# A vision tower on one core: a fifth joined tile in the tail, merged gates, last scatters in the second part, and a new hand-laid order

## The chip, the cores and the metric

One core of a Trainium2 chip runs the whole kernel. TensorE (PE, with its weight loads as PEld), VectorE (DVE), ScalarE (ACT), GpSimd (POOL) and SyncE (SP) each work through their own list of instructions in order and meet at semaphores; DMAs are issued by SyncE, ScalarE and GpSimd. The time is device microseconds for one execution. The kernel before takes 898.16 us, the median of three runs (897.67 to 900.53).

## What is computed

64 images of 64 x 64 x 3 become 16 patches of 768 numbers and one class token each: 64 sequences of 17 tokens, width 256, all in float32. Two layers with residual connections follow:

```python
h = patches(x) @ W;  h = concat([cls, h])
h = h + attention16(layernorm(h))                       # 16 heads of 16
h = h + block(layernorm(h))                             # rope, causal attention, then 8 experts of 256 x 256, top 2
h = h + gated_linear_attention(layernorm(h))            # 4 memories, top 2, capacity 9, and a shared one
h = h + moe(layernorm(h))                               # below
def moe(x):
    w, idx = top2(softmax(x @ Wr))                      # 8 experts, 256 -> 512 -> 256
    routed = sum(w * ((silu(x @ Wg[e]) * (x @ Wu[e])) @ Wd[e]) for e in idx)
    return routed + (silu(x @ Sg) * (x @ Su)) @ Sd      # the shared expert
```

In the third line the memories' attention is gated by silu(x @ w_g), and x @ w_gate picks the two memories.

## The kernel before

**Two parts.** The first part takes the tokens through everything up to the routing of the last expert layer. The second (`expert_phase`, a block of its own; the change of blocks is called the seam here) runs that layer: first tiles of the shared expert, then 24 tiles of 128 rows that were sorted by expert. Each engine enters the second part only when all have ended the first.

**The first part** works on groups of 7 sequences, 119 tokens, on partitions. There are ten groups, in pairs; the last holds one sequence, 17 tokens. Group (u, i) uses buffer set u of 0 and 1. Its work is written as generators, one set per engine, in four pieces: `begin` (patch product, first norm, queries, keys and values), `front` (both attentions, the first experts, their norms), `back` (the gated linear attention) and `route` (logits of the last layer, the place of each row, and the scatter of the rows into a table in HBM). Every `yield` cuts a piece into steps.

**The order** is laid out by hand. `PLACES` gives each step of each piece a number, per engine, and `weave` merges pieces by these numbers into one list. A middle stage weaves back and begin of one group with the front of the next and the first group's route (`all_groups`); there are eight, about 64 us each. Then comes the stage before the tail (the back of group (0, 4) with the front of the small last group), and then the tail: the back and route of the last group, with `shared`, which runs the shared expert on the first `TAIL_TILES` = 4 whole groups ("joined tiles"). A joined tile has three steps on TensorE: `gated` (two times four products for silu's input), `upped` and `downed`. Between them ScalarE computes the sigmoid from Abs, Exp, Ln and another Exp, and VectorE subtracts, multiplies twice and adds the result to the kept rows.

**TensorE's list in a middle stage before** (B back, F front, R route, b begin): F scores (2 steps), B turn, B gate and gate rows, B shared queries and keys, B shared values, F turn of the first half of the probabilities, B count, F turn of the second half, F value product of the first half, B gather, F value product of the second half, B turn of the one-hot, F output projection, B gate weights (z), and so on to F last expert product, b turn, b queries and keys, b values. **In the tail before:** gated0, upped0, gated1, B turn, B gates, B queries and keys, B values, B count, B gather, B one-hot turn, B z, B memory products, downed0, B memory values (2), B exponents 1, upped1, B exponents (4), gated2, B pair products (6), B memory output, downed1, B output, upped2, gated3, B turn, downed2, B projection, upped3, R turn, R gate, R count, downed3.

**Names and lines that the steps touch.** `gate_product` (L476) multiplies with 96 columns, `FILL_G`, though only 4 or 8 are used; `rows_product` (L483) has 256. In `back` TensorE runs both, for `w_gate1` into bank 0 and for `w_g` into bank 1, with the semaphores `gate["b"]` and `g_prod`. VectorE copies the logits (L1298) and picks the two memories; ScalarE takes the softmax (L852) and copies the gate rows (L930). In `front` VectorE reduces four blocks of scores (L1204), ScalarE exponentiates each (L884), TensorE turns them (L564), sums them (L573) and multiplies with the values (L580); ScalarE takes the reciprocal (L894), VectorE applies it (L1212), TensorE projects (L483). In GpSimd's `route` (L1106) the wait for the row numbers comes first, then the copy of the transposed rows into `xT_all` (L1109), then two indirect DMAs (L1112). In the second part `SHARED` = 5 tiles of 122 or 123 tokens cover the 612 tokens that the tail left; TensorE's products there are L1553 (gate and up) and L1581 (down), those of the routed tiles L1546 and L1573. SyncE first stores all kept rows (ten DMAs), waits for the tables and for all scatters, and loads rows (L1514). GpSimd waits for the ten stores and then adds each tile's result to the output in HBM (L1677, L1679).

Of the kernel before, what the change touches and what calls it, by code (L numbers as in the profile page):

```python
# [22 lines left out]
E = 256  # L23
KC = E // 128
# [3 lines left out]
TOK = SEQS * S  # L28
# [26 lines left out]
def pair_blocks(parts, at):  # L55
# [35 lines left out]
    "l1": [("w_gate1", KC * MEM), ("w_g", KC * E), ("wq", KC * 128), ("wks", KC * 128), ("wvs", KC * E),  # L91
# [13 lines left out]
TAIL_TILES = 4  # L105
# [4 lines left out]
def view(ap, off, *dims):  # L110
# [9 lines left out]
        "begin_first": (165.5, 414, 568.8, 641, 701.5),  # L120
        "front_first": (-440.7, -354.8, -310.1, -260.6, -258.5, -159, -132.9, -109, -77.5, -65.7, -61.1, -5, 20.8, 24.3, 51.7,
                        62.2, 117.2, 160.3, 204, 213.9, 231.6, 247.6, 270.2, 270.2, 309.9, 387.2),
        "back": (-258.9, -258.9, -258.9, -249.8, -233.7, -181.3, -128, -101.8, -30.8, -14.1, 15, 36, 36.6, 39, 41.4,
                 65, 108.8, 118.8, 124, 124, 142.4, 153.1, 196.7, 213.4, 239.1, 259.3),
        "begin": (339.6, 474.3, 523.5, 555.1, 747.1),
        "front": (-516.4, -308.9, -234.9, -226.4, -185, -159.9, -122.1, -20.5, 16.1, 27.5, 41.6, 79.5, 91.3, 161.1,
                  198.9, 220.4, 221.2, 234.4, 278.7, 279.9, 284.8, 311.2, 340.5, 375.7, 402.9, 440.3),
        "route": (298.7, 319.7, 392.8),
        "back_mid": (-271.6, -204, -181.9, -178.8, -176.2, -116.4, -73.1, -57.9, -47.5, 22.8, 67.4, 70.2, 70.2, 70.2, 75.1,
                     87.3, 113.9, 129.5, 150.7, 152.8, 164.9, 166.6, 215.3, 230.5, 246.8, 255.1),  # L130
        "front_last": (-584.8, -530.6, -220.5, -176.9, -138.1, -125.6, -68.2, -34.3, 56.3, 62.9, 100.5, 135.7, 135.7, 223.2,
                       234.7, 234.8, 237, 237, 242.9, 248.4, 261.7, 323, 350.3, 457.1, 516, 537.6),
        "route_mid": (286.5, 295.4, 409.9),
        "back_last": (-108.2, -108.2, -95, -88.8, -76.3, -71.9, -62, -59.3, -59.3, -49.3, -42.9, -39.5, -36.2, -33.1, -32.4,
                      -20.4, -6.3, -6.3, -6.2, -5.8, -5.2, -3.8, -1.2, 23.9, 52.5, 56),
        "route_last": (87, 117, 165.4),
        "shared": (-121.4, -121.4, -121.4, -54.4, -37.3, -8.1, 9.9, 43.2, 47.9, 54.9, 66.8, 166.7),
    },
    "act": {
        "begin_first": (111.9, 191.1),  # L140
        "front_first": (-465.8, -443.4, -443.4, -326.3, -287.8, -233.6, -221.3, -184.1, -120.8, -103.8, -90.6, -89.6, -78.6,
                        -74.5, -74.5, -73.8, -72.9, 9.8),
        "back": (-217.1, -210.2, -204.5, -166, -154.9, -154.9, -72.9, -1.5, 28.5, 29.4, 58.3, 58.3, 58.5, 60.5, 89.9,
                 89.9, 102.8, 120.9, 131.6),
        "begin": (224.3, 402.6),
        "front": (-494.3, -214.1, -195.6, -191.8, -175.1, -98.9, 37, 66, 92.8, 105, 105, 111, 115.9, 124.8, 130.9, 137,
                  160.3, 179.6),
        "route": (165.2, 171.6),
        "back_mid": (-377.8, -339.4, -296.4, -252.7, -243.7, -202.4, -193.8, -172.7, -148.9, -148.9, -133.4, -111.3,
                     -104.8, -89.1, -89.1, -89.1, -89.1, -80.2, 23.1),  # L150
        "front_last": (-494.7, -394, -306.4, -287.6, -258.8, -242, -145.8, -130.5, -87.8, -86.9, -80.4, -46.4, -20.9, -6.6,
                       -3.6, 7.6, 85.7, 221.8),
        "route_mid": (39.1, 93.9),
# [1747 lines left out]
```

## Time and profile before

| | |
|---|---|
| median of three runs | 898.16 us (897.67 to 900.53) |
| the profiled execution's own time | 899.32 us |
| its span, first to last instruction | 897.5 us |
| mean granted TensorE clock | 0.95 of full speed |
| busy: PE, DVE, ACT, POOL | 784.5, 517.7, 363.6, 209.4 us |

The profile is of one execution. In its timeline each line gives start, duration, engine, line of the kernel and operation, with outputs before the arrow and inputs behind it, and in brackets how long the engine was idle before, and what released it. A float32 matmul stands as two records. Duration sums of overlapping records exceed the time that passes: for a group of matmuls the distance to the next group's start is its price. The windows give, for a stretch, the busy time of each engine and the share of TensorE's full clock that was granted.

### The profile page before, as it was taken

To read this page: it belongs to the slowest core of one execution; us is meant where nothing else is said; L and a number is where in the kernel's file an instruction comes from. 1 tells how busy PE (TensorE), PEld (TensorE's weight loads), DVE (VectorE), ACT (ScalarE), POOL (GpSimd) and SP (SyncE) were. 2 spreads that over 40 slices of the span, in tenths; PEclk is the share of its full clock that TensorE was granted. 3 is DMA by queue.
4 is the path that set the end of the run, shared out by engine and by line. 5 is a ranking of instruction groups with operands and counts; after the bars stand their busy time and mean duration, and the time that the engine had idled before them with its cause. 6 is when DMAs were issued, how large, how long until landed. Compare 5 with 4: busy or idle time off the path is not lost. (4 is left out here: it accounts for less than half of the span.)

```text
span 897.5 us, 16676 instructions
## 1 busy us (share of the span) xinstructions
PE 784.5 (87%) x6338; PEld 570.1 (64%) x6338; DVE 517.7 (58%) x1623; ACT 363.6 (41%) x1001; POOL 209.4 (23%) x249
## 2 busy tenths in 40 slices
PE   4778988988988988989979889889779789999996
PEld 3556766766756756757757657656457587666664
DVE  1347567566576576685685684674564545444442
ACT  1334524524514515515416325324234245555553
POOL 2001312312312222222222213124122101222222
PEclk8799998999999999998999989989899989999999
DMA  9990000001000001000010000020046152222210
GB/s 366 337 285 1 1 2 12 2 1 45 1 1 13 1 7 39 2 12 2 1 38 8 1 12 1 2 82 2 1 175 281 50 152 40 44 45 48 45 24 1
DMA packets 23904, 49.01 MB, mean 55 GB/s; under 512 B 3677, under 2 KB 20353, under 8 KB 22289
## 3 DMA queue, kind: packets, MB, share of 16 engines
q1 hardware_dynamic: 17584, 41.23, 13.0%
q0 software_dynamic: 6096, 5.14, 3.9%
q10 hardware_dynamic: 144, 1.57, 0.5%
q8 instruction: 51, 0.84, 0.4%
q14 instruction: 29, 0.23, 0.1%
HBM read 31.97 MB, written 16.87 MB: 54 GB/s over the span
## 5 line engine op out<-in xcount | busy, mean ns | idle before, releaser
L1546 PE MATMUL ps<-arena,xsT 128*128 x192 | 90.3, 593 | 0.0
L483 PE MATMUL ps<-arena,xT 128*119 128x256 f32 (+1 forms) x240 | 72.8, 430 | 19.6 <-DVE xT L1212 16.0
L1046 POOL TENSOR_TENSOR rstd<-ve,roots 119x1 f32<-119x1 f32 (+1 forms) x60 | 34.8, 580 | 235.4 <-DVE ve L1131 235.2
L600 PE MATMUL ps<-arena,xT 128*119 128x512 f32 (+1 forms) x160 | 77.7, 611 | 0.0
L847 ACT ACTIVATE xT<-ps 128x238 f32<-128x238 f32 x70 | 26.0, 371 | 101.6 <-PE ps L467 101.5
L483 PEld LDWEIGHTS ps<-arena,xT 128*119 128x119 f32 (+1 forms) x240 | 41.7, 195 | 33.3 <-DVE xT L1212 20.6
L1679 POOL DMA_INDIRECT out_dram<-y,row_no x24 | 37.2, 1550 | 102.5 <-ACT y L1646 102.5
L884 ACT ACTIVATE arena<-ps,mxh 119x119 f32<-119x119 f32 x160 | 43.0, 384 | 26.2 <-DVE mxh L1204 26.1
L884 ACT ACTIVATE area<-ps,mxh 119x119 f32<-119x119 f32 (+1 forms) x160 | 40.3, 354 | 32.3 <-DVE mxh L1204 32.3
L1204 DVE TENSOR_REDUCE mxh<-ps 119x4 f32<-119x476 f32 (+1 forms) x80 | 45.5, 604 | 12.8 <-PE ps L554 12.5
L1546 PEld LDWEIGHTS ps<-arena,xsT 128*128 128x128 f32 x192 | 34.7, 191 | 24.2 <-issue 22.9
L496 PE MATMUL ps<-xT,arena 128*128 128x119 f32 (+1 forms) x320 | 43.5, 292 | 6.1 <-ACT xT L847 6.1
L496 PEld LDWEIGHTS ps<-xT,arena 128*128 128x128 f32 x320 | 40.3, 204 | 13.2 <-ACT xT L847 12.6
L1573 PEld LDWEIGHTS ps<-arena,hmT 128*128 128x128 f32 x192 | 36.5, 190 | 15.6 <-issue 12.0
L1573 PE MATMUL ps<-arena,hmT 128*128 x192 | 45.5, 380 | 0.8 <-ACT hmT L1637 0.8
L600 PEld LDWEIGHTS ps<-arena,xT 128*119 128x119 f32 (+1 forms) x160 | 26.1, 177 | 27.9 <-issue 26.8
L1728 DVE SCALAR_TENSOR_TENSOR ex<-ps,ex 128x512 f32<-128x512 f32 (+2 forms) x29 | 19.9, 688 | 30.9 <-ACT ex L1628 30.9
L1621 ACT ACTIVATE ex<-ps 128x512 f32<-128x512 f32 (+2 forms) x29 | 17.2, 594 | 47.4 <-PE ps L1546 30.0
L508 PE MATMUL ps<-arena 128*119 128x256 f32 x120 | 30.1, 405 | 6.8 <-DMA arena<-in_patches 6.8
L1100 POOL TENSOR_TENSOR rs<-mse,roots 119x4 f32<-119x4 f32 (+1 forms) x10 | 10.3, 1033 | 101.1 <-DVE mse L1374 101.1
L1733 DVE TENSOR_TENSOR ex<-ex,ps 128x512 f32<-128x512 f32 (+2 forms) x29 | 19.9, 685 | 20.1 <-ACT ex L1633 20.1
L476 PE MATMUL ps<-arena,xT 128*119 128x96 f32 (+1 forms) x120 | 20.9, 304 | 11.4 <-ACT xT L847 11.4
(320 smaller groups left out, 1772.9 us busy)
## 6 DMA issues: line engine op xcount, KB each, us to landing
arena<-in_experts SPq DMA_DIRECT2D x8, 1536.0 KB, 10.2
expert_rows<-blank_row SPq DMA_DIRECT2D x8, 1170.0 KB, 12.6
arena<-in_l SPq DMA_DIRECT2D x1, 3882.0 KB, 27.1
arena<-in_patches SPq DMA_DIRECT2D x10, 357.0 KB, 3.5
xs<-expert_rows SPq DMA_DIRECT2D x24, 130.0 KB, 2.1
arena<-in_l SPq DMA_DIRECT2D x1, 2789.0 KB, 12.5
arena<-in_l0f SPq DMA_DIRECT2D x1, 2700.0 KB, 18.4
arena<-in_experts ACTq DMA_DIRECT2D x1, 1536.0 KB, 7.4
```

Source lines behind the costliest of these rows:

```text
L476: last = mm(PS[u][:tk, 0, 0:FILL_G], xT[u][:, (at + c) * TOK:(at + c) * TOK + tk], view(C[w], c * n, [1, FILL_G]), start=(c == 0), stop=(c ...
L483: last = mm(PS[u][:tk, bank, 0:n], xT[u][:, (at + c) * TOK:(at + c) * TOK + tk], w[:, c * n:(c + 1) * n], start=(c == 0), stop=(c == KC - 1))
L496: last = mm(PS[u][:, j // 2, (j % 2) * TOK:(j % 2) * TOK + tk], w, xT[u][:, (2 * k + c) * TOK:(2 * k + c) * TOK + tk], start=(c == 0), sto ...
L508: last = mm(PS[u][:TOK, 2, 0:E], xp[u][:, c * TOK:(c + 1) * TOK], C["w_tok"][:, c * E:(c + 1) * E], start=(c == 0), stop=(c == FC - 1))
L600: last = mm(PS[u][:tk, 1 + j % 3, :], xT[u][:, c * TOK:c * TOK + tk], C["w_exp0"][:, c * NE0 * E + j * 512:c * NE0 * E + (j + 1) * 512], s ...
L847: return A(xT[u][:, to * TOK:(to + 2) * TOK], PS[u][:, bank, 0:2 * TOK], ACT.Copy)
L884: last = A(dA[u][:tk, hd * TOK:hd * TOK + tk], PS[u][:tk, hd // 4, (hd % 4) * TOK:(hd % 4) * TOK + tk], ACT.Exp, scale=-1.0, bias=mxh[u][: ...
L1046: G.tensor_tensor(rstd[u][:tk, :], ve[u][:tk, :], roots[:tk, 0:1], ALU.pow).then_inc(rstd_ready[half], 1)
L1204: V.tensor_reduce(mxh[u][:tk, 4 * b:4 * b + 4], view(PS[u][:tk, b, :], 0, [TOK, 4], [1, tk]), AX.X, ALU.min).then_inc(maxed, 1)
L1546: last = mm(PS[u][:, 1 + p, :], xsT[u][:, c * 128:(c + 1) * 128], view(arena[:], e_at + (p * KC + c) * FF, [1, FF]), start=(c == 0), stop= ...
L1573: last = mm(PS[u][:, 0, 256:512], hmT[u][:, c * 128:(c + 1) * 128], view(arena[:], e_at + 2 * KC * FF + c * E, [1, E]), start=(c == 0), st ...
L1679: G.indirect_dma_start(out_d, bass.IndirectOffsetOnAxis(row_no[:, j:j + 1], 0), y[t % 2][:], None, bounds_check=B * S - 1, oob_is_err=Fals ...
```

## The change

- `TAIL_TILES` goes from 4 to 5. The tail runs a fifth joined tile (three more steps on TensorE, two on ScalarE, three on VectorE); the second part has 493 tokens of the shared expert left, four tiles of 123 or 124.
- The weights `w_g` and `w_gate1` become one array `w_gg` of 260 columns; one `rows_product` writes all into bank 1 and signals `gate["b"]`. The product of 96 columns goes, and so does `g_prod`; ScalarE's copy of the gate rows waits for `gate["b"]`.
- GpSimd's `route` copies into `xT_all` as soon as the transposed rows are copied, and only then waits for the row numbers. For the last group it returns after the copy; its two scatters are issued at the head of GpSimd's list in the second part.
- All numbers of `PLACES` are new. On TensorE, middle stage: F turns of both halves come directly behind B queries and keys; B values and B count follow; then both F value products, B gather, B one-hot turn. At the end b turn moves ahead of F bias and F last expert product. On VectorE F reduces its fourth block before B routes; on ScalarE the copy of the gate rows comes behind the fourth exponential. In the stage before the tail B output turn and B projection move ahead of F's third turn and gate, on VectorE the back's gating ahead of the front's residual, and on GpSimd R copy and scatters behind the last two roots.
- TensorE's tail after: gated0, upped0, gated1, B turn, B gates, downed0, B queries and keys, B values, B count, upped1, B gather, B one-hot turn, B z, B memory products, B memory values (2), B exponents (5), gated2, B pair products (6), B memory output, B output, downed1, B turn, B projection, upped2, R turn, gated3, R gate, downed2, R count, upped3, gated4, downed3, upped4, downed4.

The diff, without the 130 lines of numbers in `PLACES` but for one pair:

```diff
-TAIL_TILES = 4
+TAIL_TILES = 5
...
-        "shared": (-121.4, -121.4, -121.4, -54.4, -37.3, -8.1, 9.9, 43.2, 47.9, 54.9, 66.8, 166.7),
+        "shared": (-129.8, -127.4, -125.3, -118.2, -44.3, -21.5, 13.3, 55.5, 110, 155, 171.3, 178.4, 179.1, 259.3, 273.2),
...
                 pe.wait_ge(turn_copied["b"], nth(i, 0, TB, u))
-                gate_product(u, tk, "w_gate1", MEM).then_inc(gate["b"], 1)
-                rows_product(u, tk, 1, C["w_g"], E).then_inc(g_prod, 1)
+                rows_product(u, tk, 1, C["w_gg"], E + MEM).then_inc(gate["b"], 1)
...
-                act.wait_ge(g_prod, nth(i, 0, 1, u))
+                act.wait_ge(gate["b"], nth(i, 0, 2, u))
                 A(gs[u][:tk, :], PS[u][:tk, 1, 0:E], ACT.Copy).then_inc(g_copied, 1)
...
             def route(u, i):
                 tk = tokens(u, i)
                 yield
+                pool.wait_ge(turn_copied["b"], nth(i, 2, TB, u))
+                G.tensor_copy(view(xT_all[:], (2 * i + u) * TOK, [GROUPS * TOK, KC], [1, TOK]),
+                              view(xT[u][:], 2 * TOK, [TOK, KC], [1, TOK])).then_inc(x_kept[u], 1)
+                if (u, i) == (1, PAIRS - 1):
+                    return
                 pool.wait_ge(cleared, (NE1 + 1) * 16)
                 pool.wait_ge(placed_rows[u], i + 2)
-                G.tensor_copy(view(xT_all[:], (2 * i + u) * TOK, [GROUPS * TOK, KC], [1, TOK]),
-                              view(xT[u][:], 2 * TOK, [TOK, KC], [1, TOK])).then_inc(x_kept[u], 1)
                 for j in (0, 1):
...
-                mark(V.tensor_copy(lg4[u][:tk, 0:MEM], PS[u][:tk, 0, 0:MEM]))
+                mark(V.tensor_copy(lg4[u][:tk, 0:MEM], PS[u][:tk, 1, E:E + MEM]))
...
     @block.gpsimd
     def _(pool):
         G = nc.gpsimd
+        pool.wait_ge(placed_last, PAIRS + 1)
+        for j in (0, 1):
+            G.indirect_dma_start(xs_d, bass.IndirectOffsetOnAxis(row_last[:LAST_TOK, j:j + 1], 0), xn_last[:LAST_TOK, :],
+                                 None).then_inc(scattered[1], 16)
         pool.wait_ge(out_stored, GROUPS * 16)
```

## Rows read from the trace of the kernel before

**Rows 1.** The page, part 1: busy us (share of the span) and instructions.

```profile
PE 784.5 (87%) x6338; PEld 570.1 (64%) x6338; DVE 517.7 (58%) x1623; ACT 363.6 (41%) x1001; POOL 209.4 (23%) x249
```

**Rows 2.** Windows: stretch, its length, busy us per engine, granted clock, DMA, GB/s.

```profile
315.93:379.50 63.57, 56.32 (x544) 41.66 (x544) 43.05 (x142) 26.07 (x81) 16.03 (x20) 1.00 0.06 17
591.85:656.67 64.82, 53.77 (x533) 34.76 (x531) 37.19 (x136) 21.35 (x81) 16.44 (x20) 0.87 0.08 29
656.67:721.27 64.60, 50.38 (x413) 40.50 (x412) 31.52 (x102) 20.65 (x48) 15.28 (x17) 0.92 0.44 176
721.27:748.10 26.83, 26.79 (x195) 25.87 (x196) 12.96 (x32) 13.23 (x23) 2.67 (x3) 0.93 0.52 141
748.10:897.50 149.40, 141.77 (x535) 88.61 (x533) 68.45 (x166) 80.98 (x146) 38.86 (x26) 0.99 0.22 34
```

**Rows 3.** Timeline, TensorE, shared tiles of the second part.

```profile
721.32 9.12 PE L1553 MATMUL ps<-xT_all,arena 128*128 128x122 f32 x64 [6.20 <-PEq L1449]
730.27 1.89 PE L1581 MATMUL ps<-arena,hm 128*122 128x256 f32 x8
732.00 3.73 PE L1553 MATMUL ps<-xT_all,arena 128*128 128x123 f32 x32
735.56 1.89 PE L1581 MATMUL ps<-arena,hm 128*122 128x256 f32 x8
```

**Rows 4.** Timeline, TensorE, middle stage: start, us, line, operation, [idle <-releaser].

```profile
340.27 0.42 PE L467 MATMUL ps<-pack_route,xn_row 119*128 119x119 f32 x2 [2.09 <-DVE xn_row L1135]
341.31 0.63 PE L476 MATMUL ps<-arena,xT 128*119 128x96 f32 x4 [0.61 <-ACT xT L847]
341.77 1.05 PE L483 MATMUL ps<-arena,xT 128*119 128x256 f32 x4
...
349.15 0.62 PE L573 MATMUL ps<-area,arena 119*32 119x119 f32 x16
...
351.20 1.12 PE L483 MATMUL ps<-arena,xT 128*119 128x256 f32 x4 [0.67 <-DVE xT L1212]
```

**Rows 5.** Timeline, the same stretch, VectorE and ScalarE.

```profile
341.97 0.16 DVE L1298 COPY lg<-ps 119x4 f32<-119x4 f32 x1 [0.63 <-PE ps L476]
...
344.43 0.65 DVE L1204 TENSOR_REDUCE mxh<-ps 119x4 f32<-119x476 f32 x1
345.11 1.11 ACT L884 ACTIVATE area<-ps,mxh 119x119 f32<-119x119 f32 x4 [0.87 <-DVE mxh L1204]
...
349.83 0.37 ACT L894 ACTIVATE rdenT<-ps 128x238 f32<-128x238 f32 x1 [0.95 <-PE ps L573]
```

**Rows 6.** Timeline around the seam: the last scatter, and SyncE's row loads.

```profile
717.07 1.07 POOL L1112 DMA_INDIRECT expert_rows<-xn_row,row_u  x1 [0.30 <-issue]
...
730.57 3.88 SPq L1514 DMA_DIRECT2D xs<-expert_rows  x3
```

**Rows 7.** Timeline, TensorE, the tail.

```profile
668.72 1.13 PE L642 MATMUL ps<-area,xn_row 17*128 17x256 f32 x4 [1.37 <-DVE area L1326]
...
671.94 1.98 PE L658 MATMUL ps<-gate_weights,area 128*64 128x128 f32 x16 [2.02 <-ACT combineT L946]
...
713.12 1.99 PE L807 MATMUL ps<-arena,v_padded 128*119 128x256 f32 x8
```

**Rows 8.** DMA issues: operation, count, median us to landing.

```profile
expert_rows<-xn_row,row_u POOLq DMA_INDIRECT x20, 3.4
```

**Rows 9.** Timeline, TensorE, end of the stage before the tail.

```profile
641.28 0.39 PE L467 MATMUL ps<-pack_route,xa 17*128 17x17 f32 x2 [2.98 <-DVE xa L1143]
...
643.42 2.06 PE L483 MATMUL ps<-arena,xT 128*119 128x256 f32 x4
...
654.85 1.89 PE L600 MATMUL ps<-arena,xT 128*17 128x512 f32 x4
```

**Rows 10.** Windows, TensorE alone, the same 21 records in two middle stages.

```profile
276.63:281.39 4.76, 4.76 (x21) 0.64 0.02 3
341.31:344.41 3.10, 3.10 (x21) 1.00 0.15 57
```

More of the change, by code:

```diff
@@ L125 @@
[L125 to L130, printed above, removed]
@@ new lines @@
+        "back": (-248, -217.8, -146.1, -126.8, -95.6, -79.7, -68.8, -23.9, -8.8, 29.5, 43.2, 46.4, 53.5, 67.9, 70.9,
+                 77.6, 81.2, 120.7, 181.7),
+        "begin": (289.1, 399.5),
+        "front": (-372.7, -219.8, -161.6, -147.5, -129.7, -76.3, 31.4, 58.2, 79.2, 89.2, 89.2, 92.1, 106.6, 132.3,
+                  132.3, 189.2, 218.1, 259.5),
+        "route": (195, 244.6),
+        "back_mid": (-464.5, -424.9, -293.3, -190.9, -177, -177, -174.8, -172.3, -149.9, -136.9, -120.7, -100.8, -100.8,
+                     -97.7, -82.5, -82.5, -72.9, -68.1, 10.5),
@@ L168 @@
-        "route_mid": (34.9,),
-        "back_last": (-88.9, 4.5, 4.5, 30.5, 48.7, 67.9, 69.6, 69.6, 75.5, 99.5),
-        "route_last": (127.2,),
+        "begin_first": (96.6,),
+        "front_first": (-461.3, -352.7, -280.1, 11.2, 170.6, 387.3),
+        "back": (-564.4, -472.6, -308.6, -308.4, -302.3, -294.3, -240.4, -240.4, -82.4, -8.8),
+        "begin": (-29,),
+        "front": (-394.6, -373, -190.8, -63.4, 132, 170.3),
+        "route": (83.9,),
+        "back_mid": (-403.4, -383.4, -335.5, -335, -335, -305.4, -301.5, -282.6, -142.9, 25.9),
@@ L171 @@
+        "front_last": (-437.3, -400.1, -249.4, -0.7, 44, 67.5),
+        "route_mid": (122.1,),
+        "back_last": (-69.9, -37.1, 34.8, 61.7, 221.3, 241.9, 250.3, 268.4, 275.6, 281.5),
+        "route_last": (281.6,),
         "shared": (),
@@ L190 @@
-        "route_last": (170.3, 170.3, 252.3),
-        "shared": (-71.4, -58.6, -35, -20, 23, 25.8, 29.6, 87.4, 105.6, 131.5, 170.2, 357.2),
+        "begin_first": (480.4, 497.4, 731.9, 870.9),
+        "front_first": (-558, -556.3, -511.8, -443.6, -343.8, -324.4, -311.7, -278.1, -255.7, -188.6, -183.9, -124.8, -109,
+                        -57.4, 52.2, 176.9, 257.5, 258.8, 330.9, 389.8, 463, 525.9, 533.5, 691.4, 762.6, 1053.1),
+        "back": (-395.9, -307, -292.7, -263.9, -239, -184.4, -167.3, -125.4, -57.7, -8.4, 44.1, 80.5, 184.7, 270.8,
+                 309.8, 353.1),
@@ L192 @@
+        "route_mid": (723.9, 736.8, 962.4),
+        "back_last": (-115, -87.6, -52.5, -26.1, -20.6, -20.6, -20, -20, -20, -17.3, -17.3, -10.4, 8.1, 28.3, 65.3, 80.4),
+        "route_last": (95.5, 161.3, 235.5),
+        "shared": (-140.8, -95.9, -76.6, -53.2, 5.7, 20.2, 58.4, 86.9, 97.8, 122, 210.4, 238.5, 243.5, 275.6, 276.4),
     },
@@ L395, in tower_kernel @@
          rms_ms, rms_ready, gs_ready, gs_scaled, g_copied) = (sem(n) for n in (
-            "g_prod", "sh_prod", "vs_prod", "sh_copied", "routed", "counted", "onehot", "weighted", "gathered",
+            "sh_prod", "vs_prod", "sh_copied", "routed", "counted", "onehot", "weighted", "gathered",
             "xg_copied", "oh_turned", "oh_copied", "qm_prod", "qm_copied", "vm_prod",
```

98 lines of the change are left out of this document (40 added, 58 removed).

## The prediction

> **What bounds the kernel now.** I began with the busy shares of the page: TensorE is busy 87% of the span [rows 1], so every gain has to come from TensorE's work or from its pauses. The windows then show three kinds of stretch [rows 2]. A middle stage (back of one group beside front of the next; eight of them) lasts 63.57 us with 56.32 busy: 7.2 us of pauses. The tail (the last group's back beside four joined tiles) lasts 64.60 us from the first shared matmul to the first of the second part, with 50.38 busy: 14.2 us of pauses, 6.20 of them at the seam between the parts [rows 3]. The second part is full: 26.79 of 26.83 us in its shared tiles, and 141.77 of 149.40 behind them. So work taken from the second part is worth its whole length, while work put into the tail costs only what its pauses don't take in. In the timeline of a middle stage [rows 4] the reader is to look at the brackets: TensorE waits 2.09 us for the normalized rows of the back, 0.61 for their transposed copy, and 0.67 before the output projection (L483 at 351.20). The last one ends a chain through three engines [rows 5], which the new order changes.
>
> **The tile that leaves the second part.** Five tiles of 122 or 123 tokens become four of 123 or 124, the routed 24 stay. The distance of two "down" groups is the price of one tile: 735.56 - 730.27 = 5.3 us [rows 3], TensorE without a pause. **Term: -5.3**, bounds -5.0 to -7.3: the first shared work takes 9.12 us for 64 records where the same 64 take 2 x 3.57 elsewhere (32 records from 732.00 to 735.56), since TensorE starts it cold after 6.20 us of rest; a shorter rest may give 2 us back. The routed tiles need nothing later than now: SyncE issues the first row load 9.3 us into the second part (730.57 against 721.27) [rows 3, 6], and TensorE turned those rows only at about 23; now it will at about 18.
>
> **The last two scatters behind the seam.** In the first part the last one starts at 717.07 and takes 1.07 [rows 6], so GpSimd ends at 718.14, 3.0 us after TensorE (713.12 + 1.99) [rows 7]; the second part starts 3.1 us later. Moved, they cost GpSimd 2.5 us at the head of its second queue. Behind them there it has only the adding stores, whose first is held by the output stores for longer than that. Landing takes 3.4 us [rows 8], so the rows are there at about 6 us, before SyncE's wait at 9.3 is over: nothing. On the first part's side the end falls back from GpSimd to TensorE and VectorE (worth up to 2.6 us), which is counted in the tail. The copy into the kept rows now precedes the scatter's waits; only later work needs it: nothing. In the stage before the tail the scatters also go behind the last two roots, so they no longer hold them: 0.3 us, taken into that stage's bounds.
>
> **The tail with five tiles.** Three pieces of 1.9 us (gate, up, down of a tile) are added, 5.6 us. I followed the new list by hand with the durations of the trace. A "down" and an "up" now stand in the pauses while the last group routes, where TensorE waits 1.37 and 2.02 us now [rows 7]. They push the gate-weight products back by 1.0 us, but 3.8 us more of shared work is done by then. Against that, no piece stands any more between the memory products and the decays (about 1.0 us of new pause), the output product waits for its copy (0.7 us), and the waits for the last norm, the transposed copy and the gates stay as they are. Behind the last count, where now one piece follows (713.12), five will: up, gate, down, up, down. The last "down" waits for a chain of four ScalarE and three VectorE steps of 0.6 us behind its gate, some 4.8 us, of which 3.8 are covered. TensorE so ends at about 719.4 instead of 715.1, VectorE's last add at 719.9, and with the same 3.1 us the second part begins 1.7 us later than now. If TensorE keeps its full clock where the denser list leaves shorter pauses (this window has 0.92 [rows 2]), it begins 2 us earlier than now; if my chain misses a wait, 3 us later. **Term: +0.5**, bounds -2 to +3, between the two ends of my chain (+1.7 and -2) and nearer the later one, since it assumes no pause that I didn't see.
>
> **The merged gates.** Per group two products of 96 columns go (four records, 341.31 to 341.77 = 0.46 us [rows 4]), four columns on 256 are added (4/256 of 0.9 us, 0.01). TensorE saves 0.45 us per group. But the routing on VectorE starts only when the merged product ends, about 0.45 us later than 341.97 [rows 5]. Queued behind that wait on VectorE is all of routing; on ScalarE the softmax waits for it and holds two of the four exponentials of the front. The Trainium skill ("TensorE: Matmul & The Clock Gate", Back-to-back issue gap) gives a warm matmul about N/2.4 + 2.5 ns; by it four records of 96 columns would cost 0.17 us, the saving would be 0.16 per group, and the sum 8 x 0.3 = 2.4 us smaller. The row shows 0.46, and the sum goes by the row.
>
> **The new order in the eight middle stages.** The important change: VectorE reduces the fourth block of scores before it routes, not behind (now at 344.43), and ScalarE copies the gates' rows behind the fourth exponential. TensorE turns both halves of the probabilities before the shared values and the count. Followed: the fourth exponential starts at 344.35 instead of 345.11; the second turn ends at 345.9 with 1.1 us of new pauses inside it; the values and the count follow till 346.95; both halves of the first value product go ahead of the gather, the second at 347.8 instead of 349.15 [rows 4]. The reciprocal on ScalarE then runs at 348.6 instead of 349.83 [rows 5], and the output projection at 350.0 instead of 351.20. The one-hot chain ends 1.4 us later than now, but its gather and copies still end with the projection, so the stage's second half, which has no pause until the second projection, starts 1.2 us earlier. In it the orders are nearly the same. At the stage's end the transposition of the next group moves ahead of the last expert product: it gives back 0.46 us of wait, takes 0.5 in front of it, and gains 0.1 at most. Bounds per stage: -1.3 (all of it) to 0 (each later start meets another wait). **Term: 8 x -1.0 = -8.0**: most of the chain's 1.2, since three engines have to keep step for it.
>
> **The stage before the tail.** Its last group has 17 tokens, and TensorE waits 2.98 us for its norm at 641.28 [rows 9]. The other group's output projection, now behind it (643.42, 2.06 us at low clock), and the turn before that (0.6) go into the wait: 2.6 us off the path, and that group's second routing starts as much earlier. If the clock also holds there (0.87 in this window [rows 2]), the last expert product, at 654.85 now, comes 4.4 us earlier. The first half of the stage gains nothing by my count. **Term: -3.0**, bounds 0 to -4.4.
>
> **Sum.** -5.3 + 0.5 - 8.0 - 3.0 = -15.8. The profiled execution took 899.32 us (span 897.5 and 1.8 around it), so 883.5; it lies 1.16 above the median of 898.16, so **882.4 us** in the median.
>
> **Rivals.** (a) *The middle gives next to nothing.* The later routing holds ScalarE's softmax and the exponentials behind it, so that the projection comes no earlier; the eight stages keep their length. With 0 for them and -3.0 before the tail, -5.3 + 0.5 - 3.0 = -7.8: 890.4 us. For it: the ends of my chain lie within 0.1 us of one another. Against it: 0.45 us of work is gone in any case. (b) *Everything at its better bound*, full clock in tail and seam: about -9.6 - 4.4 - 2 - 7.3 = -23: 875 us. (c) *Slower: the new pauses cost the clock.* The second turn now stands ahead of values and count. If the fourth exponential ends later than about 346.6 (I have 345.4, now it is 346.2), the one-hot chain behind the count becomes the last one, and the pauses of 2.3, 0.6 and 1.1 us in one stretch drop TensorE to 1.2 GHz in every stage. The same 21 records took 4.76 us at granted clock 0.64 and 3.10 at 1.00 [rows 10]: 1.66 us. It decides from 1.3 us lost per stage on, since the other terms give 7.8; at 1.7 us, 8 x 1.7 - 7.8 = +5.8: 904 us. Against it: the pause of 2.09 us there has not done this in each stage so far. (d) *The change moves work only:* the fifth tile costs the tail all of its 5.6 us, the orders give nothing, the merged gates 1: -5.3 + 5.6 - 1 = -0.7: 897 us.
>
> **How the numbers follow.** Forecast 0.55, (a) 0.25, (b) 0.08, (c) 0.07, (d) 0.05. A measurement of this kernel tells about 0.3%, 2.7 us, from no change. Faster is the forecast, (a) and (b): 0.88; same (d): 0.05; slower (c): 0.07. The range of 873 to 892 leaves out (c), (d) and the upper edge of (a).
>
> **What would show it.** Right: the second part lasts 171 us to the end instead of 176, with four shared tiles; middle stages of 62.6 us or less; the reciprocal and the projection a good microsecond earlier after the stage's start; no 2.98 us wait in the last front; GpSimd's scatters behind the seam, the seam's pause near 3.5 us instead of 6.20, and the second part starting about 10.5 us earlier than 721.27. Wrong: middle stages of 63.5 us with the pauses moved to the turns of the probabilities; a granted clock lower than now in them; a long wait of the last "down" of the tail; or a routed tile that waits for its rows.

## The result, and where the time went

The changed kernel takes 890.65 us, the median of four runs (890.18 to 892.07), against 898.11 beside it: ratio 0.9914, interval 0.9893 to 0.9936. That is 7.5 us less where 15.8 were forecast, and inside the range. It is near the 890.4 of rival (a), but that rival's account is right in a small part only, as the runs show.

The profiled execution of the changed kernel has a span of 889.2 us, 8.3 less. Its windows follow (columns as in [rows 2]): a middle stage in two halves (from the B turn to the gate-weight products z, and from z to the next B turn), the one second half that is longer, the stage before the tail, the tail, the shared tiles of the second part, and the rest. The middle stage is cut at the B turn here, not at the projection as in [rows 2].

```profile
337.45:350.12 12.67, 12.11 (x113) 10.45 (x113) 6.87 (x24) 9.58 (x32) 2.42 (x3) 0.73 0.13 46
350.12:402.23 52.11, 45.92 (x428) 33.22 (x427) 35.89 (x118) 16.77 (x50) 13.72 (x18) 1.00 0.02 6
479.69:534.92 55.23, 49.03 (x428) 34.65 (x427) 35.90 (x118) 16.76 (x50) 13.75 (x18) 0.94 0.02 6
599.30:656.87 57.57, 51.09 (x486) 31.86 (x486) 28.58 (x120) 19.98 (x78) 11.59 (x13) 0.84 0.05 22
656.87:719.94 63.07, 54.90 (x449) 44.71 (x449) 34.17 (x107) 22.82 (x52) 13.97 (x16) 0.97 0.45 179
719.94:745.07 25.13, 25.13 (x172) 22.23 (x173) 13.88 (x36) 13.34 (x23) 4.89 (x5) 1.00 0.57 156
745.07:889.20 144.13, 136.41 (x517) 85.17 (x515) 65.75 (x159) 78.14 (x141) 38.17 (x25) 0.99 0.23 34
```

The same cuts in the kernel before: a stage at full clock in its two halves, one first half at low clock, and all eight middle stages.

```profile
340.27:352.25 11.98, 10.48 (x116) 8.27 (x117) 7.59 (x25) 9.27 (x32) 2.29 (x3) 1.00 0.13 50
352.25:403.83 51.58, 45.83 (x428) 33.39 (x427) 35.45 (x117) 16.79 (x50) 13.75 (x17) 1.00 0.02 6
403.83:418.21 14.38, 13.11 (x116) 10.61 (x116) 7.57 (x25) 9.46 (x32) 2.48 (x3) 0.76 0.00 1
79.08:599.79 520.71, 462.59 (x4344) 344.11 (x4345) 344.40 (x1130) 210.50 (x655) 130.39 (x161) 0.97 0.04 10
```

All eight in the changed kernel:

```profile
80.52:599.30 518.78, 462.75 (x4312) 346.78 (x4313) 341.83 (x1128) 209.50 (x647) 130.12 (x161) 0.95 0.04 10
```

Cut at these points the two profiles differ by

| stretch | before | changed | difference | forecast |
|---|---|---|---|---|
| start, to the first B turn | 79.08 | 80.52 | +1.4 | 0 |
| eight middle stages | 520.71 | 518.78 | -1.9 | -8.0 |
| stage before the tail (from its B turn) | 56.88 | 57.57 | +0.7 | -3.0 |
| tail | 64.60 | 63.07 | -1.5 | +0.5 |
| second part | 176.23 | 169.26 | -7.0 | -5.3 |
| sum | | | -8.3 | -15.8 |

So the parts built on counting came out better than forecast, and of the 11 us that were to come from the new order before the tail, 1.2 came. The start's 1.4 us can't be put down to the change: in the runs below whose start has the changed kernel's order and no more than one filler, the first B turn is at 77.4 to 81.0 us in eight profiles and at 84.7 in one, and with the old order at 77.7 to 79.3 in three. The 0.7 us of the stage before the tail is as small beside its spread: the same orders there, without filler and with merged gates, give 56.7 to 58.3 us in four other profiles (e1, e2, e7, e8).

Two readings of the table's second line are open. Either the order gives nothing (what it gains in a first half it loses in the second), or it gives something that the clock takes: the changed kernel's mean granted clock over the eight stages is 0.95 against 0.97. TensorE in a first half of the changed kernel (timeline; the granted clock is 0.50, the 1.2 GHz level, until 344 us):

```profile
337.45 0.62 PE L466 MATMUL ps<-pack_route,xn_row 119*128 119x119 f32 x2 [2.09 <-DVE xn_row L1136]
338.62 2.06 PE L482 MATMUL ps<-arena,xT 128*119 128x260 f32 x4 [0.55 <-ACT xT L845]
340.47 1.90 PE L625 MATMUL ps<-xT_by_step,arena 128*128 128x119 f32 x8
342.17 2.89 PE L563 MATMUL ps<-pack_route,area 119*119 119x119 f32 x16
```

The wait of 2.09 us is the one of [rows 4]; behind it the products take 2.06 and 1.90 us where they take 1.11 and 1.04 at full clock (below). The granted clock is 0.50 for a while behind this pause (3 to 7 us long) in all eight middle stages of the changed kernel, and in six of eight before; [rows 4] are one of the other two, and the prediction took its durations from there.

### The profile page after: what moved, and what is told of

Read it like the earlier page. It is cut to its first block and busy times, and to the rows that moved or that the text cites. A ratio compares the mean times of both kernels' runs of the same rounds, so it can differ in the third digit from the quotient of the medians.

```text
span 889.2 us, 16593 instructions
## 1 busy us (share of the span) xinstructions
PE 784.9 (88%) x6298; PEld 571.6 (64%) x6298; DVE 513.9 (58%) x1624; ACT 362.9 (41%) x1000; POOL 208.9 (23%) x248
## 5 line engine op out<-in xcount | busy, mean ns | idle before, releaser
L482 PE MATMUL ps<-arena,xT 128*119 128x256 f32 (+3 forms) x240 | 77.0, 450 | 21.5 <-DVE xT L1213 11.3
L599 PE MATMUL ps<-arena,xT 128*119 128x512 f32 (+1 forms) x160 | 79.9, 626 | 0.0
L563 PE MATMUL ps<-pack_route,arena 119*119 119x119 f32 x160 | 27.3, 332 | 4.1 <-ACT arena L882 4.1
```

Of the source, the lines that this page charges most:

```text
L482: last = mm(PS[u][:tk, bank, 0:n], xT[u][:, (at + c) * TOK:(at + c) * TOK + tk], w[:, c * n:(c + 1) * n], start=(c == 0), stop=(c == KC - 1))
L563: last = tp(PS[u][:tk, hd // 4, (hd % 4) * TOK:(hd % 4) * TOK + tk], dA[u][:tk, hd * TOK:hd * TOK + tk], C["turner"][:tk, :tk])
L599: last = mm(PS[u][:tk, 1 + j % 3, :], xT[u][:, c * TOK:c * TOK + tk], C["w_exp0"][:, c * NE0 * E + j * 512:c * NE0 * E + (j + 1) * 512], s ...
```

## The experiments

All are timed beside the kernel before. "Filler" is TensorE work whose result nobody reads; it changes no output.

**e1 and e2: the order of the second half.** Only numbers in `PLACES` change, for the eight middle stages. TensorE's list, changed kernel (-) and run (+); e1 has both hunks, and the other engines' lists of the second half go back too; e2 has only the second hunk, with VectorE's and ScalarE's lists behind it.

```diff
-  z, qkm, F turn, B values 1, F rope turn, B values 2, F v1
+  z, qkm, F turn, B values 1, B values 2, F rope turn, F v1
...
-  F exp2, R count, F c turn, b turn, F bias, F exp3, b wait, b qk
+  F exp2, F c turn, R count, F bias, F exp3, b turn, b wait, b qk
```

> The changed kernel, with the order of the second half of the eight middle stages (behind the memory groups' query products on TensorE, and what answers to it on the other engines) as in the kernel before. Order theory: the new places of the second half (the turn between the two value products, the next group's turn ahead of the last expert product) cost the 0.53 us per stage by which it grew, so the second half goes back from 52.12 to 51.6 us, the first half keeps its 12.3, and the kernel takes 8 x 0.53 = 4.2 us less than the changed one: 886.4 us, ratio to before 0.987. Rival, handover: a first half that ends earlier makes the second longer whatever its order, since other engines set its releases: the second half stays at 52.1 and the kernel at 890.6, ratio 0.9914.

> The changed kernel, with only the end of the eight middle stages (behind the third expert product) in the order before: the next group's turn behind the last expert product again, its norm behind the third expert block on VectorE. Order theory: the stretch from the tokens' product to the last expert product goes back from 6.22 to 5.56 us, and 0.44 us is lost behind it, so 0.2 us less per stage: 8 x 0.2 = 1.8 us, 888.8 us, ratio 0.9894. Handover: nothing, 890.6, ratio 0.9914.

e1 took 889.37 us, ratio 0.9892 (0.9875 to 0.9909); e2 888.66, 0.9892 (0.9868 to 0.9917). Neither total can be told from the changed kernel's 0.9914. The windows can: a second half without low clock is 51.58 us in e1 (first line) and 51.90 in e2 (second fence), against 52.11 in the changed kernel. But in e1 every other second half looks like the second line, with a stretch at half clock that the changed kernel doesn't have there, and four of e2's are 53.3 to 53.6 (two of e2's first halves, 10.95 us, keep the full clock).

```profile
415.72:467.30 51.58, 45.83 (x428) 33.38 (x428) 35.79 (x118) 16.81 (x50) 13.86 (x18) 1.00 0.03 8
350.26:403.44 53.18, 47.42 (x429) 34.25 (x428) 35.77 (x118) 16.82 (x50) 13.84 (x18) 0.96 0.02 6
```

```profile
221.54:273.44 51.90, 46.14 (x429) 33.22 (x428) 35.75 (x118) 16.91 (x50) 13.74 (x18) 1.00 0.02 6
```

So the new places do cost 0.53 us per second half: 0.23 at the stage's end (52.12 to 51.89), 0.30 for the turn between the value products. The 0.30 lie in TensorE's own list: from z to the decays, where TensorE doesn't wait, there are 7.93 us in the changed kernel and in e2 and 7.63 before and in e1. Undone, the new places gave nothing that shows in the whole: the eight stages take 519.3 us in both profiles, against 518.8 in the changed kernel, where 4.2 less (e1) and 1.8 less (e2) were expected. The stretches at low clock took what the order gave. That had to be shown by holding the clock.

**e3 and e5: filler in the pause before the B turn**, in the changed kernel and in the kernel before.

```diff
                 yield
+                if (u, i) != (1, PAIRS - 1):
+                    pe.wait_ge(exp_read, nth(i, 1, 4, u))
+                    for n in range(4):
+                        mm(PS[u][:, 2, 0:256], C["turner"], C["w_exp0"][:, 0:256], start=True, stop=True)
                 pe.wait_ge(norm["b"], nth(i, 0, LNB, u))
                 turn(u, tk, "b", chunks(xn[u], tk))
```

> The changed kernel with four products of 256 columns (nobody reads them; the output stays the same) in TensorE's pause of 2.09 us before each turn of the back half's rows, in every stage but the tail. They take 4 x 0.46 = 1.8 us at full clock, so they fit in the pause. Clock theory: the drop of the granted clock to 0.5 behind that pause costs the first half about 1 us per stage (12.67 us at 0.73 against 11.4 to 11.9 at 0.85): the filler keeps the clock at 1.0, and the eight stages give 6 to 9 us: 882 to 885 us, ratio 0.982 to 0.985. Rival, other engines set the first half: its pauses only grow, and the time stays within 1 us of 890.6, ratio 0.991. Third: the products outlast the pause or slow its neighbours, and each stage is up to 0.5 us longer, 894.6, ratio 0.996.

> The kernel before with the same four products of 256 columns in the same pause (nobody reads them). It keeps both kernels at full clock in the middle stages, so the orders can be compared without the clock. If the order's gain is what the full-clock pieces say: the stage takes 11.98 + 51.59 = 63.57 us here against 63.06 in the changed kernel with the filler, 0.51 us per stage instead of the 1.0 of the prediction, first half 1.04 longer and second half 0.53 shorter. The kernel then takes 886 to 890 us (8 stages of 65.1 us now). Rival, the order is worth its whole forecast and only the clock took it: 64.06 per stage here.

e3 took 882.51 us, ratio 0.981 (0.9791 to 0.9828); e5 888.78, 0.989 (0.9876 to 0.9905). TensorE in e3, at the same place as above:

```profile
334.75 1.99 PE L612 MATMUL ps<-arena,pack_route 128*128 128x256 f32 x8
336.92 0.42 PE L461 MATMUL ps<-pack_route,xn_row 119*128 119x119 f32 x2 [0.17 <-DVE xn_row L1135]
337.95 1.11 PE L477 MATMUL ps<-arena,xT 128*119 128x260 f32 x4 [0.61 <-ACT xT L844]
338.90 1.04 PE L624 MATMUL ps<-xT_by_step,arena 128*128 128x119 f32 x8
339.78 1.00 PE L558 MATMUL ps<-pack_route,area 119*119 119x119 f32 x8
341.11 0.68 PE L558 MATMUL ps<-pack_route,area 119*119 119x119 f32 x4 [0.34 <-ACT area L881]
342.12 0.67 PE L558 MATMUL ps<-pack_route,area 119*119 119x119 f32 x4 [0.33 <-ACT area L881]
```

The first line is the filler, in the pause. The clock stays full and the same products take half. The half is now shorter but waits 0.34 and 0.33 us for ScalarE's exponentials, waits that the slow clock had covered. Windows of e3 (first half, second half, all eight stages), then of e5 (first and second half):

```profile
336.92:347.86 10.94, 9.66 (x113) 8.05 (x113) 6.86 (x24) 9.37 (x32) 2.42 (x3) 1.00 0.15 54
347.86:399.97 52.11, 47.84 (x436) 34.64 (x435) 35.87 (x118) 16.80 (x50) 13.74 (x18) 1.00 0.02 6
84.67:589.53 504.86, 459.14 (x4376) 341.07 (x4376) 341.58 (x1128) 208.85 (x647) 130.17 (x161) 1.00 0.04 10
```

```profile
335.11:347.09 11.98, 10.48 (x117) 8.27 (x117) 7.59 (x25) 9.27 (x32) 2.29 (x3) 1.00 0.13 51
347.09:398.68 51.59, 47.76 (x437) 34.80 (x436) 35.44 (x117) 16.80 (x50) 13.73 (x17) 1.00 0.02 6
```

That separates order and clock. At full clock a middle stage is 11.98 + 51.59 = 63.57 us before and 10.94 + 52.12 = 63.06 changed: the order and the merge together are worth 0.51 us a stage, 4.1 in eight. Eight clean stages would be 508.6 us before, and 520.7 were measured: the low clock cost 12.1. Changed, they would be 504.5, and 518.8 were measured: 14.3. So of the 4.1 us the clock took 2.2, and 1.9 are left, the table's line. The rival that the order has its whole forecast and only the clock took it (64.06 expected in e5) falls: five of e5's eight stages are 63.57, and the other three, 65.0 to 65.6, have a stretch at half clock. (In e3's profile the start was late, 84.67 us to the first B turn, so its total shows less than its stages.)

**e6: filler and the old second half together** (e3's lines with e1's order).

> The changed kernel with the filler and the old order of the second half together. Order theory: 10.94 + 51.59 = 62.53 us per stage, 8 x 0.53 = 4.2 us below the changed kernel with the filler (882.5): 878.3 us, ratio 0.977, under both kernels. Handover: 882.5, ratio 0.981, the first half growing by what the second gives.

872.08 us, ratio 0.9699 (0.9687 to 0.9712). The windows are the sum expected, 10.94 + 51.60:

```profile
332.58:343.52 10.94, 9.66 (x112) 8.06 (x113) 6.88 (x24) 9.36 (x32) 2.42 (x3) 1.00 0.14 54
343.52:395.12 51.60, 47.77 (x437) 34.82 (x436) 35.77 (x118) 16.80 (x50) 13.85 (x18) 1.00 0.02 6
```

The handover theory falls: the second half gives back what its order costs and the first keeps its 10.94. The total is 6 us under the 878.3 expected. In the profiles, e6's span is 7.4 shorter than e3's, of which 3.7 are the start, 1.3 the eight stages (4.2 from the order, less two stretches at half clock of 1.5 each that e6 has), 1.6 the stage before the tail and 0.8 the tail. So by the profiles, of one execution each, e3's total is high by its start rather than e6's low; why e3 starts late is open.

**e4, e10, e13, e12: the merged gates.** e4 is the kernel before with the merge alone, e10 is e6 with the merge undone, e13 the changed kernel with the merge undone. The edit of the last three is the diff's in reverse:

```diff
-                rows_product(u, tk, 1, C["w_gg"], E + MEM).then_inc(gate["b"], 1)
+                gate_product(u, tk, "w_gate1", MEM).then_inc(gate["b"], 1)
+                rows_product(u, tk, 1, C["w_g"], E).then_inc(g_prod, 1)
```

> The kernel before with the merged gates alone; all orders, scatters and tiles as before. By the prediction's working TensorE saves 0.45 us per group and routing starts 0.45 us later; the old order routes ahead of the fourth block of scores, on the chain. If routing is what the stage waits for: 0 per stage, 898.1 us, ratio 1.000. If TensorE's own work is what counts: 10 x 0.45 = 4.5 us less, 893.6 us, ratio 0.995.

> The filler and the old second half (872.1 us), with the gates' products separate again: two products of 96 columns ahead of the one of 256, the routing released by the first. If TensorE's saving counts once the clock is held: the first half grows from 10.94 to 11.4, 10 x 0.45 = 4.5 us, 876.6, ratio 0.975. If it is only moved (TensorE saves what routing loses, as the run with the merged gates alone suggests with 0.999): within 1 us of 872.1, ratio 0.970.

> The changed kernel with nothing but the merge undone; no filler. Theory, the merge lets the routing start 0.45 us later, which holds ScalarE's softmax and behind it two of the front's exponentials: each middle stage is 0.49 us shorter without it, and the tail 0.85 longer: 890.6 - 3.9 + 0.9 = 887.6 us, ratio 0.988. If the merge pays as the prediction has it (0.45 us of TensorE's work per group): 894, ratio 0.995. If the clock, which falls behind the same pause in both, takes what is gained: 890.6, ratio 0.9914.

e4: 897.74 us, 0.9991 (0.9972 to 1.001). e10: 870.14, 0.9674 (0.9658 to 0.969), where e6 has 0.9699. e13: 891.89, 0.9905 (0.9888 to 0.9923). In e4 the merge is worth nothing that can be measured; in e10 separate gates are 0.25% ahead, with intervals that just overlap; in e13 there is no difference again. First halves of e10, of e13, and one of e4 at full clock:

```profile
327.62:338.07 10.45, 9.81 (x117) 8.40 (x117) 6.87 (x24) 9.36 (x32) 2.42 (x3) 1.00 0.15 57
```

```profile
339.90:352.67 12.77, 12.22 (x116) 10.58 (x117) 6.87 (x24) 9.60 (x32) 2.41 (x3) 0.75 0.12 46
```

```profile
340.50:352.95 12.45, 10.07 (x112) 7.85 (x112) 7.35 (x25) 9.23 (x32) 2.33 (x3) 1.00 0.13 48
```

At full clock the merge makes a first half 0.49 us longer in the new order (10.94 against 10.45) and 0.47 in the old one (12.45 in e4 against 11.98). In e4's total this doesn't show: the clock was low in five of its first halves, not in six, and its eight stages take 520.3 us against 520.7. At low clock the merge changes little (12.67 against 12.77). ScalarE in e6 (merged; B turn at 206.01) and e10 (separate; B turn at 201.85) shows why:

```profile
208.85 0.20 ACT L848 ACTIVATE pr<-d 119x4 f32<-119x4 f32 x1 [0.70 <-DVE d L1149]
...
209.06 2.09 ACT L880 ACTIVATE area<-ps,mxh 119x119 f32<-119x119 f32 x8
```

```profile
204.21 0.20 ACT L849 ACTIVATE pr<-d 119x4 f32<-119x4 f32 x1 [0.22 <-DVE d L1150]
...
204.42 2.09 ACT L881 ACTIVATE area<-ps,mxh 119x119 f32<-119x119 f32 x8
```

The softmax (first line of each) starts 2.84 us behind the B turn when merged and 2.36 when separate, and the third and fourth blocks of exponentials, queued behind it, by as much later. TensorE saves its 0.46 us and spends it waiting for them, and the chain is 0.48 longer. At low clock TensorE itself would be the slower one, so that its saving counts and the two cancel; that fits the rows, but no run tests it.

**e7 and e8: seam and fifth tile.** e7 takes GpSimd's two last scatters back into the first part (the `return` in `route` and the two DMAs of the second part go). e8 sets `TAIL_TILES` to 4 with the tail's order of before, and leaves the scatters behind the seam.

> The changed kernel with the last group's two scatters back in the first part, behind the copy of its rows. With five joined tiles their rows are placed at 712.3, so GpSimd would end at about 715.2 us, 4 us before VectorE's last addition. Theory, the block's end waits for GpSimd's end and about 3 us behind it: 715.2 + 3.1 = 718.3, under 719.9: nothing changes, 890.6 us, TensorE's pause at the seam stays at 0.8 us. Rival, scatters in the first part cost the seam their 3 us whenever they are issued: the second part starts at 722 to 723, the pause is 3.3 to 4, 893.5 us.

> The changed kernel with four joined tiles and the tail's order of before; scatters behind the seam, merged gates and middle stages as changed. Seam theory: VectorE's last addition ends the first part, and the second starts within 0.8 us of it, at 60 us behind the tail's start instead of 64.6 and 63.1; the second part takes 5.3 us more than 169.3. Together about 892.5 us, ratio 0.9935: the fifth tile then is worth 2 us. If the seam's 3.1 us were the block's own: the tail stays near 63 us, and the kernel takes 895.5, ratio 0.997.

e7: 889.63 us, 0.989 (0.9873 to 0.9906). e8: 893.84, 0.9941 (0.9919 to 0.9963). The seam: in the changed kernel (VectorE's last addition and its first step of the second part, TensorE's first work), and in e7 (GpSimd's scatters, VectorE's two):

```profile
719.19 0.42 DVE L1446 TENSOR_TENSOR h_all<-h_all,ps 119x256 f32<-119x256 f32 x1 [2.08 <-PE ps L805]
719.94 0.23 DVE L1702 TENSOR_TENSOR over<-held,pack_route 128x72 f32<-128x72 f32 x1 [0.33 <-PEq L1450]
...
719.94 7.38 PE L1554 MATMUL ps<-xT_all,arena 128*128 128x123 f32 x64 [0.79 <-PEq L1450]
```

```profile
711.55 1.15 POOL L1106 DMA_INDIRECT expert_rows<-xn_row,row_u  x1 [8.82 <-DVE row_u L1422]
713.01 1.07 POOL L1106 DMA_INDIRECT expert_rows<-xn_row,row_u  x1 [0.30 <-issue]
...
717.31 0.42 DVE L1439 TENSOR_TENSOR h_all<-h_all,ps 119x256 f32<-119x256 f32 x1 [2.08 <-PE ps L800]
718.06 0.23 DVE L1691 TENSOR_TENSOR over<-held,pack_route 128x72 f32<-128x72 f32 x1 [0.33 <-PEq L1443]
```

The pause that was 6.20 us in [rows 3] is 0.79. Without scatters in front of it the seam costs 0.33 us behind VectorE's last addition. With them it starts 3.1 to 3.2 us behind GpSimd's end, in three kernels: 718.14 to 721.3 before ([rows 6], [rows 3]), 715.57 to 718.74 in e4, 706.41 to 709.58 in e5. In e7 that would be 714.08 + 3.17 = 717.25, and VectorE's addition ends later, at 717.73: the scatters cost nothing there. So with five tiles the move of the scatters is worth nothing, and with four it is worth much. e8's windows (tail, second part), and its TensorE at the seam:

```profile
656.40:715.54 59.14, 51.24 (x409) 40.71 (x409) 30.06 (x102) 20.76 (x48) 13.75 (x16) 0.92 0.48 191
715.54:892.00 176.46, 168.67 (x728) 114.45 (x728) 81.56 (x197) 94.23 (x169) 43.77 (x31) 0.98 0.27 51
```

```profile
715.54 9.23 PE L1547 MATMUL ps<-xT_all,arena 128*128 128x122 f32 x64 [0.79 <-PEq L1443]
```

With four tiles the tail is 59.14 us instead of 64.60: 5.5 less, by the seam almost alone, since VectorE's last addition ends 58.81 us after the tail's start in e8 and 58.90 before. The fifth tile costs the tail 3.9 (63.07) and takes 7.2 from the second part (169.26), 3.3 net, as the medians have it (893.84 against 890.65), though the intervals of the two ratios overlap. Of the 7.2, 5.3 are the tile of the prediction, and 1.9 the clock: the first 64 records take 7.38 us in the changed kernel and 9.23 in e8 (9.12 in [rows 3]). A short rest alone doesn't bring this back: e8 has the same pause of 0.79 us at the seam, but its clock fell at 709.2 us, still in the tail, and stayed at 0.50 until 719.4.

**e9 and e11: the stage before the tail, and more filler.** e9 is e6 with that stage in its old order. e11 is e9 with filler in more pauses: at the start (4 products ahead of the first norm's turn, the same line ahead of the first turns of probabilities and the second norm's turn, 2 ahead of the rope turn), and 2 each ahead of a front's last attention projection and of its last norm's turn. e12 is e11 with the gates separate.

```diff
                     yield
+                    if k == 1 and (u, i) != (0, 0):
+                        for n in range(2):
+                            mm(PS[u][:, 2, 0:256], C["turner"], C["w_exp0"][:, 0:256], start=True, stop=True)
                     pe.wait_ge(attended, nth(i, k, 2, u))
```

> The filler and the old second half (872.1 us), and the stage before the tail in its old order on all engines. Between the last middle stage's gate-weight products and the tail's first product there are 108.9 us with the new order and 106.8 in the kernel before with the filler. If the new order of that stage is what costs them: 2 us less, 870.0, ratio 0.9677. If it was only where the clock fell (both have a stretch at half clock there): within 1 us of 872.1, ratio 0.970.

> The run e9 with unread products in more pauses: 4, 4, 2 and 4 in the start's pauses of 2.7, 2.5, 1.2 and 1.9 us (and 4 ahead of the first turn of probabilities), two ahead of each front's last attention projection (pause 1.0 us) and two ahead of the turn of its normed rows (1.0). Clock theory: the stretches at half clock at 18 to 24, 30 to 37, 42 to 47 and 54 to 58 us and those behind the second projection go: 5 to 8 us below e9. Rival: the start waits for other engines and DMA, and the products of 0.46 to 0.92 us delay their successors: within 1 us of e9, or up to 3 us above it.

> The run e11 (863.3 us) with the gates' products separate. At full clock the separate products made the first half of a middle stage 10.45 instead of 10.94 us and the tail's first half 10.65 instead of 9.80: 8 x 0.49 = 3.9 less and 0.9 more, 860.4 us, ratio 0.9575. If the 2 us that separate gates gave beside e6 were a matter of where the clock fell: 863.3, ratio 0.961.

e9: 872.38 us, 0.9706 (0.9692 to 0.972), no difference from e6's 0.9699; in the profiles 107.6 us against 108.9 from the last middle stage's z to the tail. These 1.3 us aren't the order's: 1.45 is a stretch at low clock in e6's last middle stage (53.43 us against 51.98 in the second half). The stage before the tail itself takes 55.45 us in e6 and 55.66 in e9; the new order loses 0.9 in its first half (12.13 against 11.20) and gains 1.1 in its second (43.32 against 44.46). e11: 863.34, 0.9608 (0.9588 to 0.9629). Its first B turn is at 73.22 us instead of e9's 78.60, and all eight middle stages are clean. e12: 861.83, 0.9582 (0.9565 to 0.96), the fastest here, 4.2% under the kernel before and 3.3% under the changed one, with 10.45 us in every middle first half. Its profile is of its fastest execution, 856.44 us, 5.4 under its median. First half of the stage before the tail, in e9 and in e12, and then in the kernel before and in e5:

```profile
582.37:593.57 11.20, 10.16 (x113) 6.98 (x113) 4.24 (x22) 6.09 (x26) 0.61 (x1) 0.73 0.27 111
```

```profile
569.82:578.91 9.09, 7.74 (x117) 5.82 (x117) 4.51 (x23) 5.97 (x26) 0.61 (x1) 1.00 0.34 141
```

```profile
599.79:612.54 12.75, 11.77 (x116) 8.46 (x116) 4.24 (x22) 6.46 (x26) 0.61 (x1) 0.64 0.23 98
591.37:600.46 9.09, 7.74 (x117) 5.81 (x117) 4.51 (x23) 5.96 (x26) 0.61 (x1) 1.00 0.32 137
```

The kernel before and e5 differ by the filler alone, and the rest of that stage takes 44.13 us in both: the low clock there cost 3.66 us, more than the whole term of the prediction for this stage.

## Why the prediction was wrong

**What bounds the kernel: right but incomplete.** The pauses were read from a stage whose granted clock is 1.00 [rows 2, 4]. Five of eight first halves before were longer than 13 us at 0.76 to 0.87 of the clock. [Rows 10] showed it, but it was used only to price rival (c), not to ask what the stages lose already: 12 us in the eight, more than any term of the sum, and 3.7 more in the stage before the tail.

**Middle stages, -8.0, measured -1.9: the step that failed.** The account has four pieces, the first three per stage at full clock (1.53 - 0.49 - 0.53 = 0.51), the last over all eight:

- The first half's order was undersized: 11.98 to 10.45 us is 1.53, where the chain gave 1.2 for order and merge together.
- The merged gates have no term of their own; they were taken into the stages' term as work saved (0.45 us per group). They cost 0.49 us. The prediction named who is queued behind the routing (the softmax and two exponentials) and then didn't follow that queue to TensorE's turns. On the record's own duration it was right: the 96-column products take 0.47 us from their start to the next in e10 as well (0.46 in [rows 4]). The estimate of 0.17 from the formula in the Trainium skill ("TensorE: Matmul & The Clock Gate", Back-to-back issue gap) is not what this case shows, and the measurement decides. By either figure the merge would have looked like a gain, so the choice between them didn't decide.
- "In it the orders are nearly the same ... gains 0.1 at most" was wrong in sign. The second half lost 0.53: 0.30 by the turn between the value products, 0.23 by the new order at the stage's end. The bound per stage, -1.3 to 0, left a loss out without a reason; 0.51 was the whole gain.
- The clock took 2.2 us of the remaining 4.1 back. Rival (c) had the mechanism (pauses that cost TensorE its clock) with the wrong place and state: it is the pause of 2.09 us, which both kernels have. That it "has not done this in each stage so far" was true and misleading: it had in six of eight.

**Rival (a)** gave 890.4 by an unchanged middle and -3.0 before the tail. Its mechanism, ScalarE's softmax and exponentials held by the later routing, is real, but costs 0.49 us of a stage and doesn't keep the projection from coming earlier. The middle did shrink, the -3.0 didn't come, and tail and second part gave 3.7 us more than forecast; the agreement of the total is chance.

**The stage before the tail, -3.0, measured +0.7.** The 2.98 us wait [rows 9] is gone as forecast, yet the stage isn't shorter. VectorE and TensorE in the changed kernel:

```profile
640.25 0.43 DVE L1381 TENSOR_TENSOR arena<-arena,rs 119x256 f32<-119x256 f32 x1 [0.98 <-POOL rs L1098]
640.59 0.41 DVE L1221 TENSOR_TENSOR xn_row<-ps,hb 17x256 f32<-17x256 f32 x1
```

```profile
641.61 2.06 PE L482 MATMUL ps<-arena,xT 128*119 128x256 f32 x4 [0.46 <-ACT xT L845]
643.60 0.39 PE L466 MATMUL ps<-pack_route,xa 17*128 17x17 f32 x2
...
655.04 1.89 PE L599 MATMUL ps<-arena,xT 128*17 128x512 f32 x4
```

The back's gating (L1381) waits 0.98 us for GpSimd and now holds the front's residual (L1221) behind it on VectorE, so the norm on which the wait ended comes later. The projection (2.06 us at half clock, where 1.13 is the full-clock price) lies in front of the front's turn, 643.60 instead of 641.28, and the last expert product starts at 655.04 instead of 654.85. The prediction counted the work put into the wait and not that the wait's end moves. "The first half of the stage gains nothing" left out a loss: it takes 13.76 us instead of 12.75, and by e6 and e9 the new order costs it 0.9 with the filler in, about what it gains behind. The condition "if the clock also holds there" was the larger matter: it didn't hold (0.84 in the stage against 0.86), and holding it in the first half alone gave 3.66 us in e5. The filler held it there only with old order and separate gates together (9.09 us at 1.00 in e5 and e12); in e3, e6, e9, e10 and e11, which have the new order or the merge or both, that half is at 0.72 to 0.73. Why is open.

**The tail, +0.5, measured -1.5.** The chain was close: z was forecast 1.0 us later and came at 672.96 instead of 671.94 [rows 7]; TensorE's last "down" ended at 719.16 (719.4 forecast), VectorE at 719.6 (719.9). The step that failed is "with the same 3.1 us": the seam's 3.1 us belonged to the scatters, not to the change of blocks, and were gone (0.33). How much the higher clock of this window (0.97 against 0.92) helped the chain to its agreement is open.

**The second part, -5.3, measured -7.0.** The tile's price was right, and 1.7 us of clock came on top, inside the bounds of -5.0 to -7.3, though not by the shorter rest alone (e8). That the scatters cost the second part nothing was right: SyncE issues its first row load 9.9 us into it (9.3 before). But their value to the first part was put down as 2.6 us at most, and it is none with five tiles (e7) and about 5 with four (e8).

## What to carry to other kernels

Before a gain is counted in an engine's pauses, compare the same group of records at every repetition: where it takes 14.4 us in one stage and 12.0 in another at a different granted clock, the clock is the larger term, and products in the pause ahead of it may be worth more than any order (here 12 to 14 us lay in it in the middle stages). Merging two products saves nothing if the shorter one released a chain on other engines; follow the queue behind its reader to the engine that you think you relieved. When work is moved across a seam, find which engine ends last there with and without it: a move and another edit that each remove the same wait are worth only one of them.

## What the runs showed of the hardware

- Behind a pause of 2.09 us, with one of 0.55 to 0.6 soon after, the granted clock was 0.50 for 3 to 7 us, in 14 of the 16 middle stages of the two kernels. Filled with 1.99 us of products it left 0.17 us of pause, and the clock stayed at 1.00 in all eight stages of e3. The Trainium skill ("TensorE: Matmul & The Clock Gate", What's actually happening) says that the clock has two levels and follows how busy TensorE has recently been; the rows agree, 2.06 us for four records at the one and 1.11 at the other.
- Where the clock falls is sensitive to small shifts: half a microsecond taken out of the second half (e1) brought a new low stretch into every other stage, around pauses of 1.02, 0.46, 0.99 and 0.55 us that the changed kernel has at the same places, there at full clock in seven stages of eight.
- The change from one block to the next costs 0.33 us behind the last engine, but 3.1 to 3.2 us behind GpSimd when indirect DMAs are the last thing it issued. That these 3.2 us are the landing of the DMA (3.4 us from issue, [rows 8]) wasn't tried.
